# A fused gated block: epsilon as an empty group of the layernorm statistics, and new orders on five engines

## What was changed

Epsilon: each row of statistics gets three more columns, which hold a third group with count 0, mean 0 and sum of squares 256 x epsilon, so that `bn_aggr` returns the variance with epsilon in it; POOL's add goes, and VectorE writes the extra columns once at its start. Apart from that, the calls of POOL, ScalarE, VectorE and TensorE are put in another order. The products of TensorE are the same.

```diff
+    COUNTED = 6
+    STATS = COUNTED + 3
-        stats = [halves(f"stats{w}_", [P, SUB, 6]) for w in range(2)]
+        stats = [halves(f"stats{w}_", [P, SUB, STATS]) for w in range(2)]
...
                 pool.wait_ge(mv_set[w][c], j + 1)
-                nc.gpsimd.tensor_tensor(var_eps[w][c][:, j:j + 1], mean_var[w][c][:, j, 1:2], eps[:, :], ALU.add
-                                        ).then_inc(ve_set[w][c], 1)
-                pool.wait_ge(ve_set[w][c], j + 1)
-                nc.gpsimd.tensor_tensor(rstd[w][c][:, j:j + 1], var_eps[w][c][:, j:j + 1], neg_half[:, j:j + 1], ALU.pow
+                nc.gpsimd.tensor_tensor(rstd[w][c][:, j:j + 1], mean_var[w][c][:, j, 1:2], neg_half[:, j:j + 1], ALU.pow
...
+            def empty_group(w, c):
+                nc.vector.memset(stats[w][c][:, :, COUNTED:STATS - 1], 0.0).then_inc(eps_set, 1)
+                nc.vector.memset(stats[w][c][:, :, STATS - 1:STATS], EPS * D).then_inc(eps_set, 1)
```

The orders, cut to the places with the most in them:

```diff
 # POOL, start: a mask between the two powers of the first half
+            inverse_deviation(0, 0, 0)
+            band(lmask[:, :].rearrange("p (s a) -> p s a", s=2), [[-P // 2, 2], [-NL, HQ]], [[P // 2, 2], [NL, HQ]], NL)
+            inverse_deviation(0, 0, 1)
 # VectorE, start: the memsets of nm ahead of everything, the masked keys behind the statistics
             keys_low()
+            statistics(0, 1, 0, x_s[1], in_x[1], 16)
+            variance(0, 1, 0)
+            statistics(0, 1, 1, x_s[1], in_x[1], 16)
+            first_queries_low(0)
+            variance(0, 1, 1)
             pair_keys_high(0)
-            statistics(0, 1, 0, x_s[1], in_x[1], 16)
             pair_keys_high(1)
 # TensorE, start
             keep_busy(10)
+            token_transposes(0, 0)
             keys()
-            token_transposes(0, 0)
             token_transposes(0, 1)
+            first_query(0)
             fill(2, 3, (ones_set, 2))
-            first_query(0)
             first_query(1)
+            values(0)
             max_scores(0, 0, 0)
             max_scores(0, 1, 0)
-            values(0)
 # TensorE, scores of the second half
+            pair_scores(1, 0)
             max_transposes(1)
-            pair_scores(1, 0)
+            left_scores(1, 0)
             pair_scores(1, 1)
 # VectorE, middle
             head_outputs(0, 1)
+            nearest(0, W1_s, 1)
             probs_low(1, 1)
             probs_low(1, 2)
             probs_low(1, 3)
             residual(0, 0)
+            residual(0, 1)
+            statistics(1, 0, 0, x2[0], x2_set[0], 1)
+            statistics(1, 0, 1, x2[0], x2_set[0], 2)
+            variance(1, 0, 0)
+            variance(1, 0, 1)
+            head_outputs(1, 0)
+            head_outputs(1, 1)
+            normalize(1, 0, 0, x2[0], x2n[0])
             ternary(0, W1_t, 0)
...
+            ternary(0, W1_t, 1)
             normalize(1, 0, 1, x2[0], x2n[0])
 # ScalarE, ahead of the MLP
             weight_size(1, W2_s, in_w2, 1)
+            output_T(1, 0)
+            output_T(1, 1)
+            x2_T(0)
             gelu_table()
-            output_T(1, 0)
-            x2_T(0)
-            output_T(1, 1)
             gelu(0, 0)
 # TensorE, ahead of the MLP
             output_transposes(1, 0)
+            output_transposes(1, 1)
+            project(1, 0)
             x2_transposes(0)
-            project(1, 0)
-            output_transposes(1, 1)
+            project(1, 1)
             mlp_in(0, 0)
             mlp_in(0, 1)
-            project(1, 1)
```

More of the change, by code:

```diff
@@ L98, in gated_block @@
         zeros = sb("zeros", [P, KT * 2 * LPAD])
-        eps = sb("eps", [P, 1])
         neg_half = sb("neg_half", [P, SUB])
@@ L128, in gated_block @@
         x_s = halves("x_s", [P, SUB, D])
-        stats = [halves(f"stats{w}_", [P, SUB, 6]) for w in range(2)]
+        stats = [halves(f"stats{w}_", [P, SUB, STATS]) for w in range(2)]
         mean_var = [halves(f"mean_var{w}_", [P, SUB, 2]) for w in range(2)]
-        var_eps = [halves(f"var_eps{w}_", [P, SUB]) for w in range(2)]
         rstd = [halves(f"rstd{w}_", [P, SUB]) for w in range(2)]
@@ L156, in gated_block @@
         pool_chain = sem("pool_chain")
-        ones_set, warm_set, nm_zero, table_fetched, hs_set, tg_set, b2_set = (
-            sem(n) for n in ("ones_set", "warm_set", "nm_zero", "table_fetched", "hs_set", "tg_set", "b2_set"))
+        ones_set, warm_set, eps_set, nm_zero, table_fetched, hs_set, tg_set, b2_set = (
+            sem(n) for n in ("ones_set", "warm_set", "eps_set", "nm_zero", "table_fetched", "hs_set", "tg_set", "b2_set"))
         wabs_set = sem("wabs_set")
@@ L168, in gated_block @@
             sems(n) for n in ("p_act_hi_set", "p_dve_hi_set", "p_pool_lo_set", "p_dve_lo_set"))
-        st_set, mv_set, ve_set, rstd_set, xn_set = (
-            [sems(f"{n}{w}_") for w in range(2)] for n in ("st_set", "mv_set", "ve_set", "rstd_set", "xn_set"))
+        st_set, mv_set, rstd_set, xn_set = (
+            [sems(f"{n}{w}_") for w in range(2)] for n in ("st_set", "mv_set", "rstd_set", "xn_set"))
         xT_done, xT_set, q_done, q_hi_set, q_lo_set = (
@@ L182, in gated_block @@
         h_hi_set, h_lo_set, f2_done, y_set = (sems(n) for n in ("h_hi_set", "h_lo_set", "f2_done", "y_set"))
-        N_CONST = {"ident": 2, "neg_half": 4, "kmask": 7, "mask4": 8, "sel": 19, "masks": 25, "V": 27}
+        N_CONST = {"ident": 2, "neg_half": 3, "kmask": 6, "mask4": 7, "sel": 18, "masks": 24, "V": 26}
         def exp_ready(c, g):
@@ L316, in _ @@
             chain(nc.gpsimd.memset(neg_half[:, :], -0.5))
-            chain(nc.gpsimd.memset(eps[:, :], EPS))
             band(kmask[:, :], [[-DH, HH]], [[DH, HH]], DH)
@@ L321, in _ @@
             selectors()
-            inverse_deviation(0, 0, 0)
-            inverse_deviation(0, 0, 1)
             chain(nc.gpsimd.memset(ctx_left[:, :, :, LH:], 0.0))
@@ L328, in _ @@
             assert done[0] == N_CONST["sel"], done
+            inverse_deviation(0, 0, 0)
+            band(lmask[:, :].rearrange("p (s a) -> p s a", s=2), [[-P // 2, 2], [-NL, HQ]], [[P // 2, 2], [NL, HQ]], NL)
+            inverse_deviation(0, 0, 1)
+            band(pmask[:, :], [[-KP, 2]], [[KP, 2]], KP)
+            assert done[0] == N_CONST["masks"], done
+            left_keys_for_maxima()
             left_keys(KL_hi, kT_hi, kT_hi_set, kl_hi_set)
             inverse_deviation(0, 1, 0)
-            left_keys_for_maxima()
             inverse_deviation(0, 1, 1)
-            band(lmask[:, :].rearrange("p (s a) -> p s a", s=2), [[-P // 2, 2], [-NL, HQ]], [[P // 2, 2], [NL, HQ]], NL)
             left_keys(KL_lo, kT_lo, kT_lo_set, kl_lo_set)
-            band(pmask[:, :], [[-KP, 2]], [[KP, 2]], KP)
-            assert done[0] == N_CONST["masks"], done
-            pair_keys_low()
             values(0)
@@ L343, in _ @@
             assert done[0] == N_CONST["V"], done
+            pair_keys_low()
             values(1)
@@ L459, in _ @@
             context_rows()
+            first_tokens_T(0)
             keys_T()
-            first_tokens_T(0)
             first_tokens_T(1)
-            selectors_copy()
             first_queries_high(0)
@@ L467, in _ @@
             second_tokens_T()
+            selectors_copy()
+            weight_size(0, W1_s, in_w1, 0)
             values_copy(1)
-            weight_size(0, W1_s, in_w1, 0)
             second_queries_high()
@@ L474, in _ @@
             exponentials(0, 1)
-            probs_high(0, 0)
-            probs_high(0, 1)
             exponentials(0, 2)
             exponentials(0, 3)
+            probs_high(0, 0)
             exponentials(0, LEFT)
+            probs_high(0, 1)
             maxima_T(1)
@@ L484, in _ @@
             exponentials(1, 1)
+            probs_high(1, 0)
+            probs_high(1, 1)
             exponentials(1, 2)
-            probs_high(1, 0)
             exponentials(1, 3)
-            probs_high(1, 1)
             probs_high(1, 2)
@@ L496, in _ @@
             weight_size(1, W2_s, in_w2, 1)
+            output_T(1, 0)
+            output_T(1, 1)
+            x2_T(0)
             gelu_table()
-            output_T(1, 0)
-            x2_T(0)
-            output_T(1, 1)
             gelu(0, 0)
             gelu(0, 1)
+            gelu(0, 2)
             hidden_high(0, 0)
-            gelu(0, 2)
             gelu(0, 3)
@@ L507, in _ @@
             gelu(0, 5)
+            x2_T(1)
             hidden_high(0, 1)
-            hidden_high(0, 2)
-            x2_T(1)
             gelu(0, 6)
             gelu(0, 7)
-            gated_bias()
-            hidden_high(0, 3)
+            hidden_high(0, 2)
             gelu(1, 0)
             gelu(1, 1)
+            hidden_high(1, 0)
             gelu(1, 2)
-            hidden_high(1, 0)
             gelu(1, 3)
@@ L522, in _ @@
             gelu(1, 5)
+            hidden_high(0, 3)
+            hidden_high(1, 2)
+            gated_bias()
             gelu(1, 6)
             gelu(1, 7)
-            hidden_high(1, 2)
             hidden_high(1, 3)
```

(92 more changed lines are left out.)

## The computation

```python
# x: (4, 1024, 256); ctx: (4, 77, 256); 16 heads of 16; FF = 1024
def _layernorm(x, axis=-1, eps=1e-05):
    m = jnp.mean(x, axis=axis, keepdims=True)
    v = jnp.var(x, axis=axis, keepdims=True)
    return (x - m) / jnp.sqrt(v + eps)
...
    x = x + jnp.tanh(g_xattn[0]) * _L0_xattn_ref(_layernorm(x, axis=-1), ctx_1024, ctx_1024, ...)
    x = x + jnp.tanh(g_ffn[0]) * _L0_ffn_ref(_layernorm(x, axis=-1), W1, b1, W2, b2)
# xattn: q = x Wq, k = ctx Wk, v = ctx Wv, softmax(q k) v Wo, no mask and no scale
# ffn: gelu(x ternary(W1)^T + b1) ternary(W2)^T + b2, ternary(w) = clip(round(w / mean|w|), -1, 1)
```

## Baseline

| | |
|---|---|
| time, median of 2 runs | 54.14 us |
| profiled execution: time; span of its slowest core | 54.1 us; 52.4 us |
| spans of the 8 cores | 51.3 to 52.4 us |
| TensorE busy (466 matmuls) | 45.7 us, 87% |
| VectorE busy | 37.8 us, 72% |
| ScalarE busy | 35.4 us, 68% |
| POOL busy | 20.5 us, 39% |
| chain that ended last | PE 43%, DVE 18%, DMA 13%, ACT 12%, POOL 2% |

### Profiler output for the unedited kernel

The page is one execution under the profiler, slowest core; times in us unless marked ns, Lnnn a source line. Parts: engine busy times, 40 slices in busy tenths (PEclk is TensorE's granted clock), DMA queues, the critical chain, the costliest instruction groups (busy, mean ns, idle before and its releaser), DMA issues.

```text
span 52.4 us, 1342 instructions; the slowest of 8 cores (51.3 to 52.4 us)
## 1 busy us (share of the span) xinstructions
PE 45.7 (87%) x466; PEld 38.0 (73%) x466; DVE 37.8 (72%) x93; ACT 35.4 (68%) x79; POOL 20.5 (39%) x59
## 2 busy tenths in 40 slices
PE   1999999599999992999999957999999999999800
PEld 1999979367885641788588945788878888888500
DVE  3008453999954999399999979999979709986620
ACT  0905058404679999999996995398989999950000
POOL 3755930698998035002500690005620695000000
PEclk9999999999999999999999999999999999999999
DMA  0499998989971000000000000000000000000442
GB/s 0 76 363 127 233 252 305 358 246 356 325 294 50 0 0 6 0 0 13 0 0 6 0 0 0 0 13 0 0 0 0 0 0 0 0 13 0 144 173 84
DMA packets 2023, 4.50 MB, mean 86 GB/s; under 512 B 224, under 2 KB 992, under 8 KB 1760
## 3 DMA queue, kind: packets, MB, share of 16 engines
q1 hardware_dynamic: 1872, 4.33, 27.8%
q10 hardware_dynamic: 144, 0.08, 0.6%
HBM read 3.89 MB, written 0.52 MB: 84 GB/s over the span
## 4 chain that ended last, share of the span: by engine, by line
PE 43%; DVE 18%; DMA 13%; ACT 12%; issue 3%; POOL 2%; SPq 2%; DVEq 1%
PE psum L983 13%; DMA x_s<-x 13%; PE psum L1002 13%; DVE p_lo L593 6%; ACT probs L420 5%; PE psum L959 4%; PE psum L807 4%; PE psum L793 3%; ACT p_hi L358 3%; DVE o_s L602 2%; POOL rstd L260 2%; PE psum L757 2%; ACT w_mag L408 2%; DVE x L609 2%; DVE w_int L634 1%
## 5 line engine op out<-in xcount | busy, mean ns | idle before, releaser
L1002 PE MATMUL psum<-W_t,h_lo 128*128 128x256 f16 x32 | 7.3, 273 | 0.0
L1002 PE MATMUL psum<-W_t,h_hi 128*128 128x256 f16 x32 | 7.3, 272 | 0.0
L644 DVE TENSOR_TENSOR h_lo<-h_f,h_hi 128x512 f16<-128x512 f32 x8 | 5.9, 757 | 1.9 <-ACT h_hi L358 1.9
L451 ACT ACTIVATE h_f<-psum,small_s 128x256 f32<-128x256 f32 x16 | 6.8, 478 | 0.2 <-PE psum L983 0.2
L983 PE MATMUL psum<-x2T_lo,W_t 128*128 128x256 f16 x32 | 6.1, 273 | 0.0
L983 PE MATMUL psum<-x2T_hi,W_t 128*128 128x256 f16 x32 | 6.1, 273 | 0.0
L257 POOL TENSOR_TENSOR var_eps<-mean_var,eps 128x1 f32<-128x1 f32 x8 | 1.9, 233 | 10.6 <-DVE mean_var L536 10.6
L420 ACT ACTIVATE probs<-psum 128x512 f32<-128x512 f32 x10 | 5.6, 633 | 0.4 <-PE psum L902 0.4
L744 PE MATMUL psum<-ones 128*128 128x128 f32 x20 | 4.6, 429 | 1.2 <-DVE ones L655 1.2
L260 POOL TENSOR_TENSOR rstd<-var_eps,neg_half 128x1 f32<-128x1 f32 x8 | 5.1, 642 | 0.6
L744 PEld LDWEIGHTS psum<-ones 128*128 128x128 f32 x20 | 4.3, 331 | 1.2 <-DVE ones L655 1.2
(11 more groups left out here) (131 smaller groups left out, 118.9 us busy)
## 6 DMA issues: line engine op xcount, KB each, us to landing
W_s<-W SPq DMA_DIRECT2D x2, 1024.0 KB, 10.4
x_s<-x SPq DMA_DIRECT2D x2, 256.0 KB, 4.9
out<-y SPq DMA_DIRECT2D x4, 128.0 KB, 1.8
Wk_s<-Wk SPq DMA_DIRECT2D x1, 256.0 KB, 4.3
Wq_s<-Wq SPq DMA_DIRECT2D x1, 256.0 KB, 5.1
Wv_s<-Wv SPq DMA_DIRECT2D x1, 256.0 KB, 7.0
Wo_s<-Wo SPq DMA_DIRECT2D x1, 256.0 KB, 9.8
small_s<-small SPq DMA_DIRECT2D x1, 133.0 KB, 9.6
```

What stands on the lines that cost most here:

```text
L451: nc.scalar.activation(h_f[c][:, f, :], f_bank[n % 3][:, 0:TOK], ACT.Gelu, bias=b1[:, f:f + 1]).then_inc(gelu_done, 1)
L644: nc.vector.tensor_tensor(h_lo[c][:, 2 * i:2 * i + 2, :], h_f[c][:, 2 * i:2 * i + 2, :], h_hi[c][:, 2 * i:2 * i + 2, :], ALU.subtract).the ...
L1002: ins = nc.tensor.matmul(y_bank[c][j][:, 0:D], part[c][:, f, cols], W2_t[:, f, :], start=(f == 0 and part is h_hi), stop=(f == FT - 1 and ...
```

## Forecast, written ahead of the run

It took TensorE as the bound, full in the last stage, with 2.6 us of waits ahead to win from. 0.5 + 0.2 + 0.6 - 0.6 was put at about 0.7 us, 0.6 forecast: 53.5 us, range 52.7 to 54.5.

## Timing with the edit

Faster: a run takes 1.3% less time than it did.

The change makes the kernel faster, by less than 2%: the ratio of the times is 0.9871, 95% interval [0.9833, 0.9909], which on 54.14 us is 0.70 us and gives 53.44 us. Runs in which one core ran its start at the lower TensorE rate, or one die at a lower clock, are left out of the ratio; with them the median is 54.88 us after (6 of 11 timings at 54.88 us or above) against 54.14 us before (2 of 10), and whether the change makes such runs more frequent is not shown. The slowest core of the profiled execution, core 5, ran its start at the lower rate, so the profile of core 7, span 51.3 us, is shown.

The account below looks back on a forecast made before the run.

Parts of the forecast that it names:

- 0.5 us at the start: TensorE's 0.7 us wait for the masked keys: the values' products fill it, but the keys come later on VectorE; 0.5 us won.
- 0.2 us at the maxima: TensorE's 1.0 us wait: a block of scores goes ahead of the maxima's transposes; 0 to 0.3 us won, 0.2 in the sum.
- 0.6 us at the head outputs of the second half: No longer behind a normalization and a ternary step, they and both projections come 0.5 to 0.8 us earlier; 0.6 in the sum.
- the later table load: ScalarE's 1.28 us gelu table load, moved just ahead of the first gelu, gives back 0.4 to 0.8 us; 0.6 in the sum.
- the missing add: On POOL, between its start and the power's: 0.27 us, eight times, mostly not on the path; the smaller part.
- the MLP as a stage at its floor: From 32.0 to 49.1 us TensorE is busy 17.04 of 17.10 us, and the change takes no product away.

Follow-up runs that it names:

- one mask of POOL later: Against the kernel with only the empty third group, POOL's masked left-over keys for the maxima moved behind the second half's second inverse deviation; 0.9932 of the kernel before.

## Looking back

### Why the prediction was right in its time and wrong in several of its terms

The forecast was 53.5 us, 0.6 us below the kernel before, out of four terms: 0.5 us at the start, 0.2 us at the maxima, 0.6 us at the head outputs of the second half, less 0.6 us for the later table load; the missing add was taken as the smaller part, mostly off the path, and the MLP as a stage at its floor. The ratio of 0.9871 makes it 53.44 us.

The main cause of the gain is two of the parts: the new orders of the start, and the missing add. With only these two, and every order from the scores on as before, the kernel took 0.9828 of the time before; with the new orders from the scores on and without the add, but with the old start, it took 1.0001; with the missing add alone (the empty third group of the statistics in its place) 0.9971. The times alone do not tell the first of these from the whole change, whose interval it overlaps; the stretches of the trace do.

From TensorE's first query product of the second half to its last product (core 7, us; the old orders leave four products of the last projection, 0.87 us, for after the first products of the MLP, and they are counted ahead of it here):

| kernel | up to the MLP | the MLP | together |
|---|---|---|---|
| before | 20.86 | 14.83 | 35.69 |
| empty group alone | 20.49 | 14.68 | 35.17 |
| all new orders, add kept | 20.17 | 15.55 | 35.72 |
| whole change | 20.16 | 15.27 | 35.43 |

The orders of the start do not move this stretch: without the add it is 35.17 us with them and 35.16 us with the old start. From the first query product to the end of the last product ahead of the transposes of the second half's head outputs, before and then after the whole change (core 7; us, then busy us and instructions of TensorE, its weight loads, VectorE, ScalarE and POOL):

```profile
13.83:30.86 17.03, 15.96 (x245) 12.38 (x243) 14.33 (x32) 16.11 (x34) 6.82 (x13) 1.00 0.11 39
...
13.06:29.73 16.67, 15.80 (x245) 12.27 (x243) 14.32 (x33) 15.80 (x36) 5.11 (x7) 1.00 0.17 58
```

- **The start, 0.5 us: close, and its cause only in part shown.** Products of the values ahead of those of the maxima were to fill the wait for the masked keys, and that wait is gone. From the landing of the second half's x to TensorE's first query product of that half it was 5.00 us before and 4.56 to 4.69 us after, so 0.3 to 0.4 us, somewhat less than said. But the new start was tried only as a whole, and on five of eight cores no such wait was listed before. It also takes two memsets of VectorE (0.55 us together) out of this stretch, and VectorE's normalization there ends 2.98 us behind the landing (core 4 after) instead of 3.32 us (core 0 before). Which of the two counts for more is not shown.
- **The missing add, "the smaller part, mostly not on the path": the step that failed.** Alone it shortens the stretch of the table by 0.52 us. The head outputs of the second half stood in VectorE's queue behind a wait of 0.35 us for the first half's inverse deviation, which gives 0.37 us ahead of the MLP; a second such wait, 0.44 us for the second half's inverse deviation, held up transposes within the MLP, which gives 0.15 us. I had put the add off the path and did not follow that VectorE works in order, so that all that stands behind such a wait moves with it. With the new orders the head outputs no longer stand behind the wait, and the add costs nothing there, but it costs 0.28 us in the MLP (15.55 against 15.27 us).
- **And it had a price that I did not see.** With the empty group alone the start became 0.35 us longer, 5.35 against 5.00 us: POOL, 0.27 us earlier, began a float16 product 0.02 us ahead of VectorE's fourth masked key write, which then took 0.57 us instead of 0.24. With that one product put behind the next inverse deviation the stretch was 5.00 us again. The new start avoids the meeting too, so against the kernel with the empty group it wins 0.65 to 0.8 us.
- **The maxima and the head outputs, 0.2 and 0.6 us: right up to the MLP.** TensorE had done the same 245 products 17.03 us behind the first query product before, and 16.67 us after. Its wait for the maxima is 1.0 us before and 0.7 and 0.2 us after, and its idle time in this stretch 1.07 and 0.87 us. The wait for the head outputs then falls from 0.9 to 0.4 us. Together the new orders bring the first product of the MLP forward by 0.69 us for the same work (20.86 to 20.17 us, with the add kept in both).
- **The MLP at its floor: wrong.** The new orders lose there what they win ahead of it, 0.72 us with the add kept (14.83 to 15.55 us) and 0.6 us without it (14.68 to 15.27 us). After the whole change the transposed x2 is made just ahead of the MLP, and its low part comes late: the second pair of products starts 0.64 us behind the first, where it was 0.23 us before. The first product of the second layer starts 0.40 us behind the pair ahead of it, where two such pairs follow each other at 0.22 us, right behind VectorE's first low part of the gelus, and the fourth block is 0.1 us late. In all the orders from the scores on cost 0.27 us when added to the rest of the change.
- **The table load, 0.4 to 0.8 us of cost: wrong.** With the load moved back to its early place, the stretch to the last product is 35.50 us against 35.44. ScalarE then waits 1.21 us for the first product of the MLP, so the load of 1.28 us stands in a gap in either place, and the first gelu comes 0.14 us earlier with it early, which TensorE does not turn into time.

So the time came out partly by luck. A cost of the size that I gave the table load did come in the MLP, 0.6 to 0.7 us, but from the new orders of the transposed x2 and of VectorE; and a gain of 0.28 us from the add, taken as nearly nothing, made up for it together with a start that gave 0.3 to 0.4 us instead of 0.5.

Where VectorE's write and POOL's product meet, the Trainium skill has the rule, in SBUF — State Buffer, section "Who interferes with whom": a VectorE instruction in one of its two-port modes, which `tensor_scalar` can enter, contends with GpSimd for a shared pair of ports, and whichever issues first gets it for its whole instruction while the other fully blocks. By it the write had to wait for the end of the product; the trace agrees, as the write ended 0.05 us behind it. A forecast of the add would have needed this rule, not only the 0.27 us.

### What to carry to other kernels

Where an engine works in order, count what a shortened step does to everything behind it in each queue, and then look at what the earlier engine will now run beside: on POOL and VectorE 0.27 us can turn into a loss of 0.35 us. A kernel that gains from several orders at once should be tried in halves: here the start's half with the missing add is worth 1.7%, and the rest of the orders takes 0.27 us of it back. A stage in which TensorE is busy for 17.04 of 17.10 us need not be at its floor: the waits of its weight loads showed 0.3 us there, and the orders around it moved it by 0.7 us. Two stretches with fixed marks, read from the trace of every core, tell changes of 0.1 us apart where timings over the slowest of eight cores do not.

### What the runs showed of the hardware that was not expected

POOL and VectorE hold each other up at several places: the write of 0.24 us that took 0.57 us, and two combinations of the maxima, both inputs in SBUF, that took 0.35 us without such a neighbour and 0.63 and 0.96 us behind a product of POOL that had started 0.43 and 0.09 us ahead of them. Not every pair does: two memsets of VectorE took 0.55 us together beside that float16 product of POOL, which took its usual 0.54 us (with the product moved behind the next inverse deviation, core 0). Moving one call on POOL removed one meeting and made the next.

TensorE can run at its lower rate without a sign in the granted clock. The dummy products with which TensorE starts take 0.42 us at first, for the shape that later takes 0.27 us, and the rows give a granted clock of 1.00 for both. In the profiled runs of the four kernels with the new start, in which TensorE waits for the normalized x ahead of its first transposes, one core of eight kept the lower rate for longer: it took 1.83 us for the keys' eight products where the other cores took 1.01 to 1.31 us, and 1.50 to 1.86 us instead of 1.06 to 1.13 us for the eight products of the first queries. TensorE by stretches of 1 us on core 5 of the whole change (busy us, matmuls, granted clock, DMA share, GB/s):

```profile
7.00:8.00 1.00, 1.00 (x7) 1.00 1.23 350
8.00:9.00 1.00, 1.00 (x6) 1.00 1.03 293
```

Core 7 in the same run had done 11 and 12 products in these two stretches. The eight products of the keys, on core 5 and then on core 7 (ns, shortest, median and longest):

```profile
L782 PE MATMUL psum<-ctx_s,Wk_s x8: 335/417/417, 7.0 to 8.4; 128*128 128x77 f32 x8
...
L782 PE MATMUL psum<-ctx_s,Wk_s x8: 233/275/275, 6.7 to 7.5; 128*128 128x77 f32 x8
```

They follow each other at about 0.20 us on core 5 and 0.10 us on core 7, which I read as the lower and the upper of TensorE's two levels, 1.2 and 2.4 GHz. On the slow core of each of the four kernels no dummy product was shorter than 0.42 us either, so its rate had not fallen in the wait; it rose only during the first queries. What the rows do not tell is which core it is: those with waits of 0.56, 0.71, 0.83 and 1.20 us ahead of the transposes were such cores, while one with 1.30 us was not, and other cores whose dummy products were all at 0.42 us had the upper rate right behind them. Nor does it need the new start: with the old start, in the kernel with one mask of POOL later, core 6 took 0.42 us or more for each product of the keys and 2.34 us for the sixteen of the first queries, where its neighbours took 2.02 to 2.05 us. The Trainium skill warns of such records, in TensorE: Matmul & The Clock Gate, section "Seeing it yourself": clock events on trn2 have been observed to be unreliable. The trace agrees, with 1.83 us beside a granted clock of 1.00. What holds the rate down on one core, and whether the wait ahead of the transposes makes it more frequent, stays open.
